# Two chained attention layers on one core: order of work in the second layer's first block, its last maxima, and a running maximum by scalar

## The edit

In the first block of layer 1, VectorE makes the high part of the query weight, which ScalarE made, and makes chunks 2 and 3 after the statistics of the last tile instead of before them. ScalarE normalizes tiles 2 and 3 after both joins, and waits for scales that GpSimd computes for each of the two tiles apart. The two transposing DMAs are queued ahead of the wait for the stored reciprocals. The second value product is cut into halves, on both sides of the transposes. In the last block the maxima come in two groups instead of three, and the output product of the block before is cut and moved: half ahead of the last logits, half behind the first two value products. The closing pass of tile 2 comes inside the loop over the tiles, ahead of the statistics of tile 3, instead of behind the loop. The running maximum of layer 0 takes its older value as a scalar operand.

```diff
-        MAX_ENDS, LAST_ENDS = (8, 16), (8, 12, 16)
+        MAX_ENDS = (8, 16)          # for all blocks; ends_of(i) is gone
+        def scaled_count(i, n):
+            return (1, 1, 2, 3)[n] if i == 0 else 2 * i + n // 2 + 2
 # SyncE
             store_r(1)
+            for n in (0, 1):
+                turn(0, n)
             sp.wait_ge(r_stored, 16 * 2)
             for i in range(NB):
-                if i == 0:
-                    for n in (0, 1):
-                        turn(i, n)
 # TensorE, first block
                     value_product(L_BANKS[0], wv1_sb, 0, 0).then_inc(kv1_psum_ready, 1)
+                    value_product(L_BANKS[1], wv1_sb, 1, 0, 0, KC // 2)
...
                 for n in range(turned_in(i), QT):
                     transposes(i, n)
                 if i == 0:
-                    value_product(L_BANKS[1], wv1_sb, 1, 0).then_inc(kv1_psum_ready, 1)
+                    value_product(L_BANKS[1], wv1_sb, 1, 0, KC // 2).then_inc(kv1_psum_ready, 1)
 # TensorE, last block
             output1(i - 1, 2, 2)
+            output1(i - 1, 3, 0, 2)
             logits1(i, 3)
-            output1(i - 1, 3)
             sums1(i, 0)
             sums1(i, 1)
             values1(i, 0)
             values1(i, 1)
             residual_last(2)
+            output1(i - 1, 3, 2)
             sums1(i, 2)
 # ScalarE
             def normal0(i, n):
-                act.wait_ge(nm0_ready, 2 * i + n // 2 + 1)
+                act.wait_ge(nm0_ready, scaled_count(i, n))
...
-                else:
-                    act.wait_ge(w1_loaded, 32)
-                    for k in range(KC):
-                        nc.scalar.activation(wq1_hi[:, k, :], s_stage[:, k * E1:(k + 1) * E1], ACT.Copy,
-                                             scale=g0_col[:, k:k + 1]).then_inc(w1_hi_ready, 1)
                 normal0(i, 0)
                 split(i, 0)
                 normal0(i, 1)
                 split(i, 1)
...
                 join(i, 0)
                 yt_high(i, 0)
-                if not before:
-                    normal0(i, 2)
-                    normal0(i, 3)
                 join(i, 1)
                 yt_high(i, 1)
-                if before:
-                    normal0(i, 2)
-                    ...
+                normal0(i, 2)
+                if turned_in(i) > 2:
+                    split(i, 2)
+                normal0(i, 3)
 # VectorE
-    nc.vector.tensor_tensor(m_all[part, i:i + 1], m_all[0:32, i - 1:i], quad_top[0:32, :],
-                            ALU.max).then_inc(run_max_ready, 1)
+    nc.vector.tensor_scalar(m_all[part, i:i + 1], quad_top[0:32, :], m_all[0:32, i - 1:i], None,
+                            ALU.max).then_inc(run_max_ready, 1)
...
             def wq1_low(k):
                 if k == 0:
                     dve.wait_ge(xb_stored, 16 * NB)
+                    dve.wait_ge(w1_loaded, 32)
+                nc.vector.tensor_scalar(wq1_hi[:, k, :], s_stage[:, k * E1:(k + 1) * E1], g0_col[:, k:k + 1], None,
+                                        ALU.mult).then_inc(w1_hi_ready, 1)
                 dve.wait_ge(w1_hi_ready, k + 1)
                 nc.vector.scalar_tensor_tensor(...)
...
                 moments0(i, 2)
-                if i == 0:
-                    wq1_low(2)
-                    wq1_low(3)
                 rows0(i, 3)
                 statistics0(i, 3)
                 moments0(i, 3)
                 if i == 0:
+                    wq1_low(2)
+                    wq1_low(3)
                     divisors0(6, 7)
                     factors0(slice(0, P), 3, 2, NB)
-                    v1_copy(0)          # now just ahead of v1_copy(1)
...
             i = NB - 1
+            for h in heads(C1 - 1):
+                scores_and_max1(i, h)
             head_max(i, 1)
             shift1(i, 1)
-            for h in heads(C1 - 1):
-                scores_and_max1(i, h)
-            head_max(i, 2)
-            shift1(i, 2)
...
             for n in range(QT):
                 statistics_last(n)
                 moments1(i, n)
                 variance_last(n)
                 center_last(n)
-            for n in range(QT - 2, QT):
-                (the closing pass of tile n)
+                if n >= QT - 2:
+                    finish_last(n)      # the closing pass of tile n
 # GpSimd
-                scales0(i, 0)
+                scales0(i, 0, 2)
                 if not before:
-                    scales0(i, 1)
+                    scales0(i, 2, 3)
+                    scales0(i, 3, 4)
```

More of the change, by code:

```diff
@@ L40, in cross_attention_program @@
     with ExitStack() as ctx:
-        MAX_ENDS, LAST_ENDS = (8, 16), (8, 12, 16)
+        MAX_ENDS = (8, 16)
         N_MAX = len(MAX_ENDS)
-        def ends_of(i):
-            return MAX_ENDS if i < NB - 1 else LAST_ENDS
         TURNED = 3
@@ L99, in cross_attention_program @@
         put(ctx, "mx1 key_mx", [P, 32])
-        put(ctx, "sh1", [P, len(LAST_ENDS), 32])
+        put(ctx, "sh1", [P, N_MAX, 32])
         put(ctx, "tile_mx quad_top head_sh neg_mx m_eps", [P, 1])
@@ L535, in key_product, with value_product @@
                 return last
-            def value_product(dst, w, b, n):
-                for k in range(KC):
+            def value_product(dst, w, b, n, first=0, end=KC):
+                for k in range(first, end):
                     last = nc.tensor.matmul(dst[:], ctx_sb[:, k, b * KEYS:(b + 1) * KEYS],
@@ L1065, in exponential1 @@
             def exponential1(i, h):
-                g = [h < end for end in ends_of(i)].index(True)
+                g = [h < end for end in MAX_ENDS].index(True)
                 act.wait_ge(shift1_ready, shifts(i, g))
@@ L1124, in _ @@
                 yt_high(i, 0)
-                if not before:
-                    normal0(i, 2)
-                    normal0(i, 3)
                 join(i, 1)
                 yt_high(i, 1)
-                if before:
-                    normal0(i, 2)
-                    if turned_in(i) > 2:
-                        split(i, 2)
-                    normal0(i, 3)
+                normal0(i, 2)
+                if turned_in(i) > 2:
+                    split(i, 2)
+                normal0(i, 3)
                 if turned_in(i) > 2:
@@ L1146, in _ @@
                     act.wait_ge(kv1_psum_ready, C1 + B)
+                    act.wait_ge(w1_loaded, 32)
+                    act.wait_ge(w1_hi_ready, KC)
                     nc.scalar.activation(wo1_hi[:].rearrange("p c n -> p (c n)"), s_stage[:, 2048:4096],
@@ L1404, in head_max @@
                 step = N_MAX * i + g + 1
-                dve.wait_ge(scores1_ready, H1 * i + ends_of(i)[g])
+                dve.wait_ge(scores1_ready, H1 * i + MAX_ENDS[g])
                 nc.vector.transpose(key_mx[:], mx1[:]).then_inc(row1_ready, 1)
@@ L1550, in _ @@
                 else:
+                    v1_copy(0)
                     v1_copy(1)
@@ L1622, in center_last, with finish_last @@
                                                in1=g1_b[:], op0=ALU.subtract, op1=ALU.mult).then_inc(last_centered, 1)
+            def finish_last(n):
+                dve.wait_ge(last_centered, n + 1)
+                dve.wait_ge(rstd1_ready, NB + n + 2)
+                nc.vector.scalar_tensor_tensor(out=z1_last[:, n, :], in0=z1_last[:, n, :], scalar=rs1[:, n:n + 1],
+                                               in1=be1_b[:], op0=ALU.mult, op1=ALU.add).then_inc(final_ready, 1)
             for n in range(QT):
@@ L1628, in _ @@
                 center_last(n)
-            for n in range(QT - 2, QT):
[L1631 to L1634, removed]
+                if n >= QT - 2:
+                    finish_last(n)
         @block.gpsimd
@@ L1690, in a1_low, with scales0 @@
                                         ALU.subtract).then_inc(a1_ready, 1)
-            def scales0(i, half):
-                ts, step = slice(2 * half, 2 * half + 2), 2 * i + half + 1
-                pool.wait_ge(mv0_ready, QT * i + 2 * half + 2)
+            def scales0(i, first, last):
+                ts, step = slice(first, last), scaled_count(i, first)
+                pool.wait_ge(mv0_ready, QT * i + last)
                 nc.gpsimd.nop(nofuse=True)
@@ L1804, in _ @@
                         a1_low(i - 1, c)
-                    scales0(i, 1)
+                    scales0(i, 2, 4)
                     for n in (0, 1):
```

## The computation

```python
# x: (2, 2048, 512), ctx: (2, 128, 512), float32; two cross-attention layers, 16 heads each
def layer0(q, kv, mask):                # head size 64
    qh, kh, vh = q @ Wq + bq, kv @ Wk + bk, kv @ Wv + bv        # split into heads
    attn = einsum('bqhd,bkhd->hbqk', qh, kh) * mask
    attn = exp(attn - max(attn)) * mask                         # one maximum over everything
    attn = attn / (sum(attn, -1) + 1e-15)
    x = einsum('hbqk,bkhd->bqhd', attn, vh) @ Wo + bo + q
    return (x - mean) / sqrt(var + 1e-5) * gamma + beta
def layer1(q, kv):                      # head size 32
    attn = softmax(scaling * (q @ Wq.T) @ (kv @ Wk.T))          # per head
    x = q + (attn @ (kv @ Wv.T)) @ Wo.T + bo
    return (x - mean) / sqrt(var + 1e-5) * gamma + beta
out = layer1(layer0(x, ctx, mask), ctx)
```

## The kernel as it stood

| | us |
|---|---|
| median of 3 runs (lowest to highest) | 838.0 (837.96 to 842.07) |
| the profiled execution | 841.44, its span 839.6 |
| TensorE (PE) busy | 820.4 (98%) |
| VectorE (DVE) busy | 552.4 (66%) |
| GpSimd (POOL) busy | 476.9 (57%) |
| ScalarE (ACT) busy | 457.7 (55%) |

### One profiled run, no edit

How to read it: one execution, slowest core, us unless ns; L and a number is a source line. 1 busy time by engine, 2 the same in 40 slices (tenths; PEclk the granted TensorE clock), 3 DMA queues, 4 the chain that set the end, 5 groups by cost and what they waited for, 6 DMA issues and landing times.

```text
span 839.6 us, 12623 instructions
## 1 busy us (share of the span) xinstructions
PE 820.4 (98%) x4564; PEld 556.2 (66%) x4564; DVE 552.4 (66%) x1285; ACT 457.7 (55%) x579; POOL 476.9 (57%) x307
## 2 busy tenths in 40 slices
PE   9999999999999999897999999999999999999997
PEld 6777475756657574474767677587686775876744
DVE  3568676757676675964864855756648557566577
ACT  4415463736455464626465673865746738657262
POOL 2022404032230403254789989899889898996646
PEclk9999999999999999998999999999999999999989
DMA  9518535261616053897192461562625615512002
GB/s 307 213 30 300 193 120 191 76 217 51 253 38 243 15 202 105 251 359 203 43 222 67 139 188 39 146 168 84 192 65 139 188 38 145 169 51 76 1 26 75
DMA packets 73661, 118.13 MB, mean 141 GB/s; under 512 B 27776, under 2 KB 34176, under 8 KB 73600
## 3 DMA queue, kind: packets, MB, share of 16 engines
q1 hardware_dynamic: 72640, 117.00, 44.8%
q10 hardware_dynamic: 960, 0.34, 0.2%
HBM read 77.47 MB, written 34.08 MB: 133 GB/s over the span
## 4 chain that ended last, share of the span: by engine, by line
PE 81%; POOL 5%; DMA 4%; DVE 4%; issue 2%; ACT 2%; SPq 2%; DVEq 0%; POOLq 0%; ACTq 0%
PE bank L545 18%; PE bank L546 17%; PE bank L547 17%; PE bank L607 7%; PE bank L577 6%; PE bank L584 6%; PE bank L747 3%; PE bank L766 2%; POOL a_raw L1678 2%; POOL a_lo L1683 1%; DMA wk_sb<-wk 1%; DMA sums_dram<-sums_out 1%; DMA r_bc<-r_dram 1%; PE bank L533 1%; DVE scores L1399 1%
## 5 line engine op out<-in xcount | busy, mean ns | idle before, releaser
L1641 POOL TENSOR_TENSOR x_lo<-x_raw,x_hi 128x2048 fp32r<-128x2048 f32 (+1 forms) x8 | 35.6, 4447 | 196.5 <-ACT x_hi L928 180.8
L545 PE MATMUL bank<-wo_lo,a_hi 128*128 128x512 f32 x320 | 127.6, 399 | 0.0
L546 PE MATMUL bank<-wo_hi,a_lo 128*128 128x512 f32 x320 | 124.9, 390 | 0.0
L547 PE MATMUL bank<-wo_hi,a_hi 128*128 128x512 f32 x320 | 124.6, 389 | 0.0
L1253 DVE CUSTOM_DVE_ANT_0 scores<-bank,mask_f 128x512 f32<-128x512 f32 x128 | 80.9, 687 | 51.9 <-PE bank L577 51.9
L1683 POOL TENSOR_TENSOR a_lo<-a_raw,a_hi 128x1024 fp32r<-128x1024 f32 x32 | 78.2, 2448 | 44.3 <-ACT a_hi L1023 43.5
L545 PE MATMUL bank<-x_lo,wq_hi 128*128 128x512 f32 x256 | 101.2, 395 | 0.5 <-DVE q_lo L1242 0.5
L546 PE MATMUL bank<-x_hi,wq_lo 128*128 128x512 f32 x256 | 99.7, 390 | 0.0
L547 PE MATMUL bank<-x_hi,wq_hi 128*128 128x512 f32 x256 | 99.7, 389 | 0.0
L940 ACT ACTIVATE q_hi<-bank,bq_sb 128x512 fp32r<-128x512 f32 x64 | 44.1, 690 | 100.9 <-PE bank L547 97.3
L1068 ACT ACTIVATE scores<-scores,sh 128x512 f32<-128x512 f32 x128 | 80.2, 709 | 21.9 <-DVE sh L1424 21.8
(11 more groups left out here) (183 smaller groups left out, 1736.2 us busy)
## 6 DMA issues: line engine op xcount, KB each, us to landing
u_dram<-u_out SPq DMA_DIRECT2D x8, 2048.0 KB, 7.2
a_raw<-u_dram SPq DMA_DIRECT2D x32, 512.0 KB, 4.4
r_bc<-r_dram SPq DMA_DIRECT2D x56, 256.0 KB, 5.1
x_raw<-x_t SPq DMA_DIRECT2D x8, 1024.0 KB, 5.6
xn<-x_n SPq DMA_DIRECT2D x8, 1024.0 KB, 5.2
xb_dram<-xn SPq DMA_DIRECT2D x8, 1024.0 KB, 5.8
z<-xb_dram SPq DMA_DIRECT2D x32, 256.0 KB, 2.9
out<-z SPq DMA_DIRECT2D x6, 1024.0 KB, 4.9
```

What stands on the lines that cost most here:

```text
L545: nc.tensor.matmul(dst, lh, rl, start=first, stop=False)
L546: nc.tensor.matmul(dst, ll, rh, start=False, stop=False)
L547: return nc.tensor.matmul(dst, lh, rh, start=False, stop=last)
```

## On the chip

The kernel needs nearly the same time, 0.38% less.

| | before | changed |
|---|---|---|
| median, 8 runs each (lowest to highest) | 837.98 us (836.84 to 842.07) | 836.11 us (835.09 to 838.48) |
| ratio of the runs, 95% interval | | 0.9962 (0.9945 to 0.9978) |
| span of the profiled execution | 839.6 us | 836.5 us |

A forecast was written before the change was run, and what follows sets the result against it. TensorE, busy 98% of the span, was taken as the bound, leaving only its waits, low-clock time and last steps: 1.5 + 4.2 + 1.5 + 0.7 = 7.9 us, less 0.7, giving 830.8 us, range 827.5 to 835.0.

The forecast's parts named there:

- the running maximum: Layer 0: the scalar form is not held up by GpSimd's subtraction, exponentials start up to 1.85 us earlier; 1.5 us gained.
- the first block of layer 1: ScalarE freed, transposing DMAs earlier, half the value product filling the hole: query product at about 390.5, 4.2 us gained.
- the last block's order: Tail: half the output product fills the hole ahead of the last logits, TensorE no longer late; 1.5 us gained.
- the closing passes: End of the run: interleaving the closing passes takes half of 1.40 us off, 0.7 us gained.
- less 0.7: Taken off the sum of the four gains for what DMA landings keep back: 0.7 us.
- the query product starts 4.2 us earlier, so 4.2 us are gained: First block of layer 1: query product at about 390.5, counted as 4.2 us gained, VectorE's extra four multiplies covered.
- The transposes were to come some 2 us earlier: First block of layer 1: with ScalarE freed and transposing DMAs ahead of the reciprocals' wait, transposes come some 2 us earlier.

## Afterwards

### Why the prediction was wrong

The direction was right: a gain was forecast, and 0.38% was measured. Its size was not: 830.8 us was forecast, with 827.5 at the least and 835.0 at the most, and 836.1 was measured. The forecast summed four gains of TensorE, 1.5 for the running maximum, 4.2 for the first block of layer 1, 1.5 for the last block's order and 0.7 for the closing passes, less 0.7. In the two traces they come to about nothing, 1.65, 2.0 and -0.3.

**The main cause: the first block's gain was taken back within 16 us, by two chains that bind one behind the other.** The step "the query product starts 4.2 us earlier, so 4.2 us are gained" failed in its second half. The first query product did start 4.35 us earlier (395.08 to 390.73), but partly by another way than forecast. The transposes were to come some 2 us earlier: the tiles that the DMAs transpose were taken up by ScalarE 2.4 us earlier (383.15), TensorE's own transposes only 0.49 (387.93). Most of the gain is the part of the value product behind them, which took 1.88 us instead of 5.50. Which of the edits to this block gave how much was not tried singly. And the third part of the block's logits started only 0.46 us earlier. Counted from the first value product it came after 31.20 us, 31.79 before; in three other traces with the same code in this block it came after 29.85 to 30.62, so 0.6 to 1.9 us were kept there.

The first bound is VectorE. The low part of the output weight (wo_lo), which it makes between two pieces of the query, now fell beside a GpSimd product and took 3.90 us, 2.80 before. TensorE waited 0.57 us for the scores behind it, then took them one by one, and ran its next products at the low clock (0.43 us apart instead of 0.23; granted clock 0.89 in 397 to 412, 1.00 before). From the first to the third part of the logits it took 14.35 us, 10.61 before. With that instruction moved behind the first scores the same stretch took 10.36 us and the third part came 3.0 us earlier, counted from the first value product; yet the time was no shorter (ratio 0.9975, the changed kernel 0.9962). TensorE then waited 1.65 us at 438 to 441 for the low parts of layer 1's attention output, which GpSimd makes, and that gave back 2.5 us.

That is the second bound. GpSimd's chain, which multiplies the next block's layer 0 result with the reciprocals and makes its low parts, starts at 390.16, when the reciprocals land; before, it started at 392.20, right behind GpSimd's low parts of the normalized rows. It then takes 24.4 us to the residual scaling (414.61), behind which the next loads stand, and GpSimd's low parts for TensorE at 441 come later still. So it started only 2.0 us earlier, and TensorE had already waited 0.74 us for the last of those low parts in the kernel before. In the run with wo_lo moved GpSimd lost 2 us to wo_lo as well, so part of the second bound there is the edit's own. With GpSimd's order changed alone (each product ahead of the low part of the tile before) the time stayed (0.9963). With both done, the stretch from the first value product to the last block's logits shrank to 413.58 us, from 417.25 in the changed kernel and 418.90 before; the same code as the changed kernel's gave 415.81 to 417.76 in four traces. The ratio was then 0.9947 (0.9928 to 0.9966), whose interval overlaps the changed kernel's, so this cause rests on the traces, one of each kernel, and not on the times.

**No gain of the running maximum was seen at the end.** The forecast counted 1.5 us since TensorE waits for the exponentials behind it. The cause was read rightly: by tensor_tensor one 32x1 update lasted 2.0 us until GpSimd's subtraction ended, by the scalar form all 28 take 0.20, and the last values of layer 0 start 1.1 us earlier. The failed step is that this reaches the end. The next stage waits for rows loaded from memory (3.44 us in the trace), these landed no earlier, and TensorE waited 1.5 us for the bank that this sum frees. With the old form put back the ratio was 0.9956 (0.9941 to 0.9972), no slower, though such intervals do not exclude 1 us. What holds those loads was not tried. In the queue's waits they stand behind the store of layer 0's last but one block, 3.5 us before and 3.8 in the changed kernel, and then behind a store of reciprocals that VectorE makes from this very maximum. That store went out at 343.98 instead of 344.55, but its landing was then waited for 1.9 us instead of 0.8, and the rows' loads were issued 0.5 us later than before (355.07, 354.55).

**The last block gains 2.0 us in the two traces and 0.8 in the experiment; 1.5 was forecast.** The reason given fits. Half of the output product ahead of the last logits fills the hole, the granted clock in 803 to 811 is 1.00 instead of 0.57, and the first closing product comes 2.0 us earlier against the logits before it. With three groups and the old order put back into the changed kernel the stretch from those logits to the end of the run grew by 0.8 us and not 2.0. The granted clock in 803 to 811 was 0.79 there, not 0.57, so part of the 2.0 seems to hang on when the clock falls; this was not tested.

**The interleaved closing passes cost 0.3 us; 0.7 gained was forecast.** The pass of tile 2 was sized by its time alone, 0.70 us, in a gap of VectorE that was long enough. It took 1.69 us beside GpSimd's adding of beta to tile 1, and the statistics of tile 3 started late. With both passes behind the loop each took 0.7 us again, and the end came 4.25 us behind the last closing products' start instead of 4.59; it is 4.25 in the kernel before too, and 4.59 to 4.66 in all six traces with the pass inside the loop.

Three of these places are the same thing: a VectorE instruction that reads two tensors of SBUF and a GpSimd tensor_tensor did not run together. Here they are 2.0 us for a 32x1 update, 3.90 us for wo_lo, and 1.69 us for a closing pass; the other way round, GpSimd's product that started 0.24 us behind wo_lo took 4.47 us instead of 2.4. The Trainium skill, in "SBUF — State Buffer" under "SBUF: two separate sides", says that such an instruction of VectorE and one of GpSimd that reads SBUF contend for a shared pair of ports, that whichever starts first holds it for the whole instruction, and that the other blocks fully. The traces agree: wo_lo, which starts at 396.72, ends 2.15 us behind the GpSimd product that ends at 398.47, and the closing pass 0.56 us behind the addition that ends at 830.93. The forecast saw this where the change removes it and did not look where the moved work would meet it.

The scalar form was not held up for the 32x1 update, but it is no rule for every size. In the changed kernel's first block VectorE adds a scalar operand to one 64x128 tensor twice; these rows are from the timeline:

```profile
384.92 1.68 DVE L1322 TENSOR_SCALAR den<-den,eps 64x128 f32<-64x128 f32 x2
385.25 1.27 POOL L1709 TENSOR_TENSOR yt_lo<-yt_raw,yt_hi 128x512 fp32r<-128x512 f32 x1 [0.20 <-ACT yt_hi L1057]
```

The two took 1.68 us, 0.60 in the kernel before, and ended 0.08 us behind the GpSimd instruction.

### What to carry to other kernels

A wait of TensorE that is shortened is gained only as far as every chain that TensorE meets next has moved with it: for each, read its start in the trace (a landing, another engine's instruction) and ask whether the change moves that start. Where VectorE and GpSimd both work on SBUF tensors, an instruction moved beside one of the other engine can take up to its own time plus what is left of the other's (2.44 and 1.75 us for wo_lo, 3.90 measured); a change that fills a gap of VectorE has to be laid over GpSimd's row as well. If two edits show nothing one by one, try them together before dropping either.

### What was not expected of the hardware

In the changed kernel and the six kernels made from it the code up to the second stage is the same but for the running maximum, and yet the first sum that waits for rows from memory started anywhere from 363.6 to 366.2 us, and the first value product from 378.9 to 382.4. In each trace that sum starts 0.1 us behind a landing. So landings moved this sum by 2.6 us from one execution to the next, nearly as much as the whole change gains. From the first value product on, the same code still took 415.8 to 417.8 us to the last block's logits, while the tail behind them, where its code was the same, repeated to 0.06 us (36.77 to 36.83 in five traces).
